# MoE loop of a two-layer block: gathered rows transposed by DMA from SBUF to SBUF instead of on TensorE

**Trace summary.** How to read it: one execution, slowest core, us unless ns; L and a number is a source line. 1 busy time by engine, 2 the same in 40 slices (tenths; PEclk the granted TensorE clock), 3 DMA queues, 4 the chain that set the end, 5 groups by cost and what they waited for, 6 DMA issues and landing times.

```text
span 585.1 us, 13849 instructions
## 1 busy us (share of the span) xinstructions
PE 429.9 (73%) x4770; PEld 355.0 (61%) x4774; DVE 456.0 (78%) x990; ACT 308.9 (53%) x743; POOL 228.2 (39%) x312
## 2 busy tenths in 40 slices
PE   2678884931599999999999403988899884187284
PEld 1577773931599999999989301676667663132042
DVE  2488888779399989999898225599987997979883
ACT  2377776620134553455444401789987896355560
POOL 5011110006346454654543654377765670000043
PEclk9699998555599999999999855589875997589776
DMA  8156551320011222112311293000000000000012
GB/s 260 78 197 229 202 189 55 108 86 1 28 55 64 63 84 88 59 63 63 112 54 45 87 195 61 20 20 20 18 18 9 18 1 1 0 2 0 0 54 91
DMA packets 25502, 40.88 MB, mean 70 GB/s; under 512 B 3488, under 2 KB 20160, under 8 KB 25472
## 3 DMA queue, kind: packets, MB, share of 16 engines
q1 hardware_dynamic: 16480, 24.45, 12.6%
q0 software_dynamic: 8224, 16.00, 10.5%
q10 hardware_dynamic: 768, 0.09, 0.1%
HBM read 31.22 MB, written 9.31 MB: 69 GB/s over the span
## 4 chain that ended last, share of the span: by engine, by line
PE 45%; DVE 23%; issue 11%; ACT 9%; DMA 6%; POOL 2%; DVEq 2%; SPq 1%; ACTq 0%; POOLq 0%
PE ps L681 16%; PE ps L692 6%; PE ps L767 3%; PE ps L757 3%; DMA xs<-planes 3%; DVE nm L1381 3%; ACT region_w L996 2%; PE ps L848 2%; ACT region_w L906 2%; ACT region_w L1005 2%; PE ps L643 2%; DVE region_w L1483 2%; DMA xs<-in_x 2%; PE ps L596 2%; PE ps L601 1%
## 5 line engine op out<-in xcount | busy, mean ns | idle before, releaser
L681 PE MATMUL ps<-region_r,region_x 128*128 128x128 f16 x1872 | 113.3, 222 | 3.8 <-DVE region_x L1305 2.1
L681 PEld LDWEIGHTS ps<-region_r,region_x 128*128 128x128 f16 x1872 | 109.7, 99 | 5.9 <-issue 3.1
L996 ACT ACTIVATE region_w<-ps,nm 128x128 f32<-128x128 f32 x256 | 75.6, 411 | 7.4 <-DVE nm L1381 7.4
L479 POOL DMA_INDIRECT planes<-region_r,dest_i x39 | 48.2, 1237 | 69.9 <-DVE region_r L1298 69.8
L934 ACT ACTIVATE region_r<-ps 128x512 f32<-128x512 f32 x39 | 23.3, 597 | 76.8 <-PE ps L681 76.8
L692 PE MATMUL ps<-region_r 128*128 128x256 f16 x468 | 57.5, 273 | 1.9 <-DVE region_r L1293 1.9
L1388 DVE TENSOR_TENSOR region_w<-ps,region_w 128x512 f16<-128x512 f32 x64 | 44.0, 687 | 10.9 <-ACT region_w L1005 10.0
L767 PE MATMUL ps<-ident,region_w 128*128 128x128 f32 x256 | 50.9, 333 | 1.2
L1381 DVE TENSOR_REDUCE nm<-ps 128x4 f32<-128x512 f32 x64 | 43.6, 682 | 9.2 <-PE ps L757 9.2
L472 POOL DMA_INDIRECT xg_in<-rows_kept,source_i x39 | 40.0, 1025 | 21.9 <-issue 10.7
L692 PEld LDWEIGHTS ps<-region_r 128*128 128x128 f16 x468 | 44.0, 98 | 6.6 <-DVE region_r L1311 2.1
(11 more groups left out here) (239 smaller groups left out, 966.1 us busy)
## 6 DMA issues: line engine op xcount, KB each, us to landing
region_x<-in_experts SPq DMA_DIRECT2D x16, 768.0 KB, 4.4
xs<-planes POOLq DMA_DIRECT2D x6, 512.0 KB, 9.0
xs<-in_x SPq DMA_DIRECT2D x4, 512.0 KB, 8.7
region_r<-in_ctxT POOLq DMA_DIRECT2D x16, 128.0 KB, 3.4
rows_kept<-region_x SPq DMA_DIRECT2D x16, 128.0 KB, 1.7
region_w<-in_ctxT SPq DMA_DIRECT2D x16, 128.0 KB, 2.1
out_x<-region_r SPq DMA_DIRECT2D x16, 128.0 KB, 1.7
stage<-in_w_down SPq DMA_DIRECT2D x1, 704.0 KB, 4.2
```

Source lines behind the costliest of these rows:

```text
L479: pool.indirect_dma_start(out=planes[:, :], in_=y_out[:, n % 2, :], in_offset=None, out_offset=bass.IndirectOffsetOnAxis(ap=dest_i[:, n:n ...
L681: last = mm(bank(1 + 2 * k.p + n // HC)[:, n % HC * P:(n % HC + 1) * P], w[:, c, n * P:(n + 1) * P], xgT[:, k.p, (a + c) * P:(a + c + 1) * P],
L996: last = act.activation(pr1[:, s % 2, j * P:(j + 1) * P], bank(4 + s)[:, j * P:(j + 1) * P], ACT.Exp, bias=nm1[:, s, j:j + 1])
```

**Starting point.**

- median of 3 runs: 583.74 us (580.99 to 585.53)
- profiled execution, its own time: 586.7 us
- its span: 585.1 us
- TensorE matmuls busy: 429.9 us (73%)
- VectorE busy: 456.0 us (78%)
- ScalarE busy: 308.9 us (53%)
- GpSimd busy: 228.2 us (39%)
- transposes of gathered rows (L670), first and last start: 152.2 and 317.3 us
- chain that ended last: up matmuls (L681), down matmuls (L692): 16% and 6% of the span

**Reference program.**

```python
def _L0_ffn_ref(x, w12, w3, gate_w):          # x (16,128,256), w12 (8,1024,256), w3 (8,256,512)
    TOP_K = 2
    E = gate_w.shape[0]
    H = w3.shape[-1]                          # 512
    scores = jnp.einsum('btd,ed->bte', x, gate_w)
    topk_scores, topk_idx = jax.lax.top_k(scores, TOP_K)
    topk_probs = jax.nn.softmax(topk_scores, axis=-1)
    total_probs = jnp.sum(jax.nn.one_hot(topk_idx, E, dtype=topk_probs.dtype) * topk_probs[..., None], axis=-2)
    h12 = jnp.einsum('btd,ehd->bteh', x, w12)
    h1, h2 = (h12[..., :H], h12[..., H:])
    hidden = jax.nn.silu(h1) * h2
    expert_out = jnp.einsum('bteh,edh->bted', hidden, w3)
    return jnp.sum(total_probs[..., None] * expert_out, axis=-2)

x = x + _L0_xattn_ref(_layernorm(x), ctx_1024, ctx_1024, ...)
x = x + _L0_ffn_ref(_layernorm(x), ...)
x = x + _L1_xattn_ref(ctx_1024, _layernorm(x), ctx_1024, ...)
x = x + _L1_ffn_ref(_layernorm(x), ...)       # weights and activations rounded to 8 bit steps
```

**Change tried.** The four transposes per tile on TensorE and ScalarE's copy out of PSUM are gone. SP issues four DMA transfers per tile instead, each of which transposes one 128x128 block of fp16 from `xg_in` to `xgT`. The up matmuls and the gathers wait for these transfers (`m_turned`); the transfers of tile n wait for its gather and for the up matmuls of tile n-2. The two later loads of the staging buffer are issued between them, after tiles 15 and 30.

```diff
@@ -293,13 +293,14 @@
         w_hi, w_lo = sem("w_hi"), sem("w_lo")
         kept = sem("kept")
         m_in = [sem("m_in0"), sem("m_in1")]
+        m_turned = [sem("m_turned0"), sem("m_turned1")]
         m_back = [sem("m_back0"), sem("m_back1")]
         r_p, r_split, r_tile, r_whot, r_dest = [
             sem(n) for n in ("r_p", "r_split", "r_tile", "r_whot", "r_dest")]
         back_in = [[sem(f"back_in{n}_{j}") for j in range(TOPK)] for n in range(5)]
         ln3_mv, ln3_pw = sem("ln3_mv"), sem("ln3_pw")
-        m_w12, m_w3, m_tr, m_trc, m_u, m_s, m_h, m_hh, m_hl, m_y, m_yc = [
-            sem(n) for n in ("m_w12", "m_w3", "m_tr", "m_trc", "m_u", "m_s", "m_h", "m_hh", "m_hl", "m_y", "m_yc")]
+        m_w12, m_w3, m_u, m_s, m_h, m_hh, m_hl, m_y, m_yc = [
+            sem(n) for n in ("m_w12", "m_w3", "m_u", "m_s", "m_h", "m_hh", "m_hl", "m_y", "m_yc")]
         c_kin = [sem("c_kin0"), sem("c_kin1")]
         g_one, g_two = sem("g_one"), sem("g_two")
         st_done = sem("st_done")
@@ -318,6 +319,7 @@
             sem(n) for n in ("st0", "st2", "a_f1", "a_f2", "c_f1", "c_f2", "c_f3", "e_f")]
 
         NBD = P // DH
+        TURN = 2 * DC * 16
         EARLY = 2
         LAST = Tile(NB - 1, (NB - 1) % 2, (NB - 1) // 2)
 
@@ -327,6 +329,7 @@
 
         BACK = [(0, 2), (2, 4), (4, 8), (8, 12), (12, T)]
         L1_PERIOD, L1_BESIDE = 15, 36
+        LOAD_UP_AT, LOAD_DOWN_AT = L1_PERIOD, 2 * L1_PERIOD
 
         pieces = [[(wraw[0:IROWS[c], c, :], wqb[0:IROWS[c], w, c, :], IROWS[c], w * IC + c)
                    for c in range(IC)] for w in range(2)]
@@ -358,20 +361,40 @@
             steps(sp, T, [(0, keep)])
 
             full = I // P
-            for n, src in enumerate((w_gate, w_up)):
+
+            def load_gate_up(n):
+                src = (w_gate, w_up)[n]
                 if n > 0:
                     sp.wait_ge(l1q_ready, n)
                 sp.dma_start(wraw[:, 0:full, :],
                              src[0:full * P, :].rearrange("(c p) d -> p c d", p=P)).then_inc(l1w_in[n], 16)
                 sp.dma_start(wraw[0:I - full * P, full, :], src[full * P:I, :]).then_inc(l1w_in[n], 16)
-            sp.wait_ge(l1q_ready, 2)
-            sp.dma_start(wdraw, w_down.rearrange("(c p) i -> p c i", p=P)).then_inc(l1w_in[2], 16)
+
+            def load_down():
+                sp.wait_ge(l1q_ready, 2)
+                sp.dma_start(wdraw, w_down.rearrange("(c p) i -> p c i", p=P)).then_inc(l1w_in[2], 16)
 
 
             def load_keys(k):
                 at_least(sp, c_k, k.t - 1)
                 sp.dma_start(k1s[:, k.p, :, :],
                              ctxT[k.t, :, :].rearrange("(c p) s -> p c s", p=P)).then_inc(c_kin[k.p], 16)
+
+            def turn(n):
+                sp.wait_ge(m_in[n % 2], (n // 2 + 1) * 16)
+                if n >= 2:
+                    sp.wait_ge(m_u, n - 1)
+                for c in range(2 * DC):
+                    sp.dma_start(xgT[:, n % 2, c * P:(c + 1) * P], xg_in[:, n % 2, c * P:(c + 1) * P],
+                                 transpose=True).then_inc(m_turned[n % 2], 16)
+
+            load_gate_up(0)
+            for n in range(NT):
+                turn(n)
+                if n == LOAD_UP_AT:
+                    load_gate_up(1)
+                if n == LOAD_DOWN_AT:
+                    load_down()
 
             sp.wait_ge(m_w3, NT)
             for t in range(2):
@@ -468,7 +491,7 @@
             pool.wait_ge(kept, 16 * T)
             def gather(n):
                 if n >= 2:
-                    pool.wait_ge(m_tr, n - 1)
+                    pool.wait_ge(m_turned[n % 2], n // 2 * TURN)
                 pool.indirect_dma_start(
                     out=xg_in[:, n % 2, :], in_=rows_kept[:, :], out_offset=None,
                     in_offset=bass.IndirectOffsetOnAxis(ap=source_i[:, n:n + 1], axis=0)
@@ -663,16 +686,8 @@
             last.then_inc(r_at, 1)
 
 
-            def m_transposes(k):
-                pe.wait_ge(m_in[k.p], (k.half + 1) * 16)
-                bk = bank(0).bitcast(f16)
-                for c in range(2 * DC):
-                    last = nc.tensor.transpose(bk[:, c * P:(c + 1) * P],
-                                               xg_in[:, k.p, c * P:(c + 1) * P], ident_h[:, :])
-                last.then_inc(m_tr, 1)
-
             def up(k):
-                pe.wait_ge(m_trc, k.t + 1)
+                pe.wait_ge(m_turned[k.p], (k.half + 1) * TURN)
                 pe.wait_ge(m_w12, k.t + 1)
                 high, low = w12_now[k.p]
                 terms = [(a, w, c) for c in range(DC) for a, w in ((0, high), (0, low), (DC, high))]
@@ -694,7 +709,7 @@
                               start=(m == 0), stop=(m == len(terms) - 1))
                 last.then_inc(m_y, 1)
 
-            steps(pe, NT, [(1, up), (2, m_transposes), (0, down)])
+            steps(pe, NT, [(1, up), (0, down)])
 
 
             n = 0
@@ -925,10 +940,6 @@
 
             nc.scalar.preload_act_table(ACT.Silu)
 
-            def m_tcopy(k):
-                act.wait_ge(m_tr, k.t + 1)
-                act.copy(xgT[:, k.p, :], bank(0).bitcast(f16)[:, 0:2 * D]).then_inc(m_trc, 1)
-
             def silu(k):
                 act.wait_ge(m_u, k.t + 1)
                 act.activation(sil[:, k.p, :], bank(1 + 2 * k.p), ACT.Silu, scale=1.0 / WS).then_inc(m_s, 1)
@@ -953,7 +964,7 @@
                     if at == len(pieces[n]):
                         last.then_inc(l1q_ready, 1)
 
-            steps(act, NT, [(1, silu), (2, m_tcopy), (1, high), (0, round_beside)], peel=L1_BESIDE)
+            steps(act, NT, [(1, silu), (1, high), (0, round_beside)], peel=L1_BESIDE)
 
 
             def copy_gate_up(w):
```

**Predicted.** The prediction took TensorE to bound the MoE loop, its period falling from 4.21 to 3.98 us. It summed 583.7 - 9.0 (transposes removed) + 2 (loop start and queueing) to about 576.5 us, range 572 to 625.

**Effect.** New time over old: 1.072, so slower.

The kernel after takes 623.88 us (622.70 to 628.78, 4 runs), the kernel before 582.38 us: a ratio of 1.072, 95% interval 1.064 to 1.080. It is slower by 41.5 us. The prediction was 576.5 us.

The account below looks back on a forecast made before the run.

Parts of the forecast that it names:

- TensorE sets the pace before the change, and its four transposes cost 0.23 us per tile: MoE loop: TensorE bounds the 4.21 us period; removing four transposes saves 0.23 us per tile, 9.0 us over 39 tiles.
- VectorE, with 3.78 us per tile, just doesn't cap the gain: MoE loop: VectorE needs 3.78 us per tile, under the predicted period of 3.98 us.
- 2 us go to the start of the loop and to loads: MoE loop: 2 us off the gain for its start and transfers queued behind the two weight loads.
- If each transposing transfer takes SP 0.5 to 0.8 us, they fit: SP's queue in the MoE loop: four transfers per tile land in 3.7 to 4.9 us and just fit.
- The strongest way to slower: MoE loop: serial 1.3 us transfers make gather and transfers 4.95 us per tile, 613 us; slower by over 1%: chance 0.40.
- the round of gather, transfers and landing over two tiles: MoE loop, slower case: refilling the source after its transfers takes 9.9 us for two tiles, 4.95 per tile.
- The range: Whole kernel: 572 to 625 us, with chances 0.42 faster by over 1%, 0.18 within 1%, 0.40 slower.

**Why the prediction was wrong.**

The main cause: SP needs about 1.27 us to issue one transposing DMA, the same for blocks of 128 and of 64 rows, and the change asks for four per tile one after another on its one queue. That is 5.1 us per tile where TensorE had needed 4.21 us, so the loop of 39 tiles is paced by SP's issue and the kernel takes 623.9 us instead of 582.4 us. With the same four transfers as plain copies (0.60 us of issue each) it takes 573.8 us, with two transposing ones per tile 574.4 us.

Point by point:

- *TensorE sets the pace before the change, and its four transposes cost 0.23 us per tile: the period would fall from 4.21 to 3.98 us.* Right for a kernel in which SP keeps up: with plain copies, and with two transposing transfers per tile, the period was 3.99 us. In the kernel after it rose to 5.1 us.
- *VectorE, with 3.78 us per tile, just doesn't cap the gain.* Right for most tiles, by the same 3.99 us. With plain copies TensorE waited for VectorE's copies of weights at 4 of the 39 tiles, 0.3 to 1.5 us each.
- *2 us go to the start of the loop and to loads, so about 576.5 us.* (The terms add up to 576.7 us.) The two kernels in which SP kept up came at 573.8 and 574.4 us. The start, from the first gather to the first up matmul, cost 4.9 us more than before in the kernel after and 2.4 us more with plain copies, so the term was about right where SP kept up, and it decided nothing. That the sum comes so near those two times is luck in part. From the first gather to the end of the loop the trace with plain copies is 5.5 us shorter than the one before (171.0 against 176.5 us), where the sum has 7 us. The other part of the 9 us between the medians was not gained in the loop: the unchanged part behind the loop took 251.5 us in one profiled execution and 259.2 us in the other, at granted clocks of 0.80 and 0.74.
- *If each transposing transfer takes SP 0.5 to 0.8 us, they fit.* This is the step that failed. The sum held nothing for SP's issue; in its place the loop grew by 34.7 us. The 0.5 to 0.8 us came from no row: the profile before had no such transfer, and the rows that the prediction used were landings of plain ones. The issue took 1233 ns at the median and 1.27 us with what lies between two of them. A plain copy of the same block took 601 ns, about half. The Trainium skill, in VectorE: DVE Perf Modes, under The three transpose paths, has 1309 ns for a 128x128 block of bf16 by DMA and 390 ns on TensorE. The figure for the DMA is near the 1233 ns for which an fp16 block held SP here, and a transfer landed later than that (2.4 us after the start of the issue, at the median, for blocks of 64 rows). The figure for TensorE is not what four of them cost here, 0.22 us together. Four times the Trainium skill's DMA figure, an estimate, are 5.2 us per tile, which is more than the 4.21 us that were there.
- *The strongest way to slower: 1.3 us each, in series, 613 us.* The cost was right, though no row of the profile before showed it, and the mechanism was wrong. It took the round of gather, transfers and landing over two tiles (9.9 us, or 4.95 per tile) as the bound. But one queue that is busy for 4 x 1.27 = 5.1 us per tile bounds the loop alone, before any latency. That the round isn't it was shown with four buffers for the gathered rows: GpSimd's wait fell from 98.5 to 7.8 us and the kernel still took 624.1 us.
- *The range.* 623.9 us lies just inside 572 to 625 us, but the side was wrong: faster and slower had been put nearly level, 0.42 to 0.40, on a cost that nothing had measured.

The SP issue time isn't the time of moving the data. This is seen where an issue stands apart, in the kernel with two transposing transfers per tile: SP had been free for 1.8 us and issued from 206.14 to 207.24 us. Stretches (A:B, length, busy time of PE, PEld, DVE, ACT, POOL, granted clock, share of the DMA engines, GB/s):

```profile
206.14:207.14 1.00, 1.00 (x13) 0.91 (x11) 1.00 (x2) 0.36 (x1) 0.75 (x1) 1.00 0.00 0
207.14:207.24 0.10, 0.10 (x6) 0.10 (x4) 0.09 (x1) 0.00 (x0) 0.05 (x1) 1.00 0.00 0
207.24:207.39 0.15, 0.15 (x6) 0.15 (x4) 0.08 (x1) 0.12 (x1) 0.15 (x1) 1.00 0.45 111
```

The DMA engines are idle for the whole issue and start as it ends; their share is 0.45 in the next 0.15 us. The kernel after has the same pattern within its unbroken row of issues, here from 252.97 to 254.15 us:

```profile
252.97:253.25 0.28, 0.19 (x2) 0.00 (x0) 0.24 (x1) 0.01 (x1) 0.00 (x0) 1.00 0.37 88
253.25:253.65 0.40, 0.00 (x0) 0.00 (x0) 0.35 (x1) 0.40 (x1) 0.00 (x0) 1.00 0.03 0
253.65:254.18 0.53, 0.10 (x2) 0.11 (x3) 0.47 (x3) 0.21 (x1) 0.00 (x0) 1.00 0.01 3
```

By the pattern of the issue that stands apart, the work in the first 0.28 us belongs to the transfer issued before. In the 0.9 us behind it the DMA engines are nearly idle, 0.03 and 0.01, while SP is still not free for the next. A look at the share of the DMA engines (0.30 in the loop) would have said that there is room, and there was; the sequencer had none.

Contention isn't part of the cause either: the up matmuls take 222 ns before and after, and the same bytes as plain copies cost nothing. GpSimd's gathers did take longer in the kernel after, 1370 ns at the median against 978 ns, but with four buffers for the gathered rows they were back at 978 ns and the kernel took the same time.

What makes up the 1.2 us within SP stays open. Whether one instruction that turns several blocks would cost one issue instead of four was not tried.

**What to carry to other kernels.**

Work that moves from a compute engine to a DMA queue has to be priced by the time the issuing engine is held per instruction, times the number of instructions in one period, before any latency or bandwidth is looked at: here 4 x 1.27 us against a period of 4.21 us. If the profile holds no such instruction, a price taken from another kind of DMA is a guess (a plain one of the same block: 0.60 us), and the forecast should give weight to the case in which it is twice that. In the profile after, look for the engine or queue without gaps, here SP with 49 issues in 62.83 us; the longest wait, here GpSimd's 98.5 us, can belong to an engine that only runs ahead.

**What the runs showed of the hardware.**

- A transposing DMA of fp16 from SBUF to SBUF holds SP for 1.22 to 1.23 us at the median, and as long for 64 rows of 128 (1229 ns) as for 128 rows (1233 ns). Behind a pause of SP it was 1.09 to 1.12 us. A plain copy of the 128-row block holds it for 0.60 us. Splitting each transfer in two took the kernel from 624 to 821 us (one run).
- The duration of such an instruction isn't that of its data: in one that stood apart from others, the DMA engines' share was 0.00 from its start to its end, 1.10 us, and 0.45 in the 0.15 us behind it.
- The first up matmuls, which had waited for four transfers, started 1.14 us after the end of the fourth issue with transposing transfers and 1.28 us after it with plain copies. Landing, counted from the start of the issue, took 2.4 us at the median for transposing transfers of 64 rows.
